# A fused scan and expert layer: statistics made ahead, a reordered end of the scan, and routing weights turned by VectorE and written by small DMAs

## The chip, the cores and the metric

The kernel runs on one core of a Trainium2 chip. The metric is the device time of one execution in microseconds, the median of several runs. Five engines work side by side, each with its own queue of instructions: TensorE (PE), VectorE (DVE), ScalarE (ACT), GpSimd (POOL) and SyncE (SP), which here only issues transfers.

## What is computed

Eight sequences of 512 tokens with 128 features pass through two blocks, each modulated by a condition c.

```python
mod = (silu(c) @ wmod)                      # sa, ca, ga, sb, cb, gb for each of the 8 sequences
h = layernorm(x) * (1 + ca) + sa
xn = layernorm(h) * ln_gamma + ln_beta
delta, B_t, gate = sigmoid(xn @ w_delta + b_delta), xn @ w_in + b_in, sigmoid(xn @ w_gate + b_gate)
hs[t] = tanh(hs[t-1] * delta[t] @ A + B_t[t])          # a scan over 512 tokens, 16 states
x = x + ga * ((hs @ C) * gate + h)
h = layernorm(x) * (1 + cb) + sb
scores = softmax(h @ classifier.T)                     # 32 routed experts and 8 zero experts
w = 2.5 * scores where (scores + bias) is in the top 6, else 0
out = h * sum(w[:, 32:]) + sum over 32 experts of w_e * ((silu(h @ Wg_e.T) * (h @ Wu_e.T)) @ Wd_e.T)
x = x + gb * out
```

## The kernel before

The work has three parts, and each engine's order is written out by hand with semaphores between the engines.

**Setup, 0 to about 48 us.** The eight sequences (batches) are loaded by sixteen DMAs, half of each from SP's queue and half from ScalarE's. For each batch there are two norms. For the first, VectorE takes statistics (`spread`, four bn_stats, L859, and `moments`, four bn_aggr, L866), GpSimd makes the reciprocal deviation (`rstd`, L487 to L492), and ScalarE normalises (`first`, L654). VectorE then applies scale (L911) and shift (L921) and takes the statistics of the second norm, whose normalisation is ScalarE's `second` (L662), but VectorE's for the last batch (L962). VectorE's `step` interleaves the second norm of one batch with the first norm's statistics two batches ahead. TensorE transposes the result (L1383), ScalarE applies gamma and beta (L668), TensorE projects (L1365) and makes three of the gates ahead (`hold_gate`). Before all that VectorE splits the gate's bias in three bf16 parts and mixes them into a three-row tile `bg_rows` (L870 to L882). A chain of small operations on the modulation (L893 to L902) lies between the first statistics and the first scale.

**Scan, about 48 to 78 us.** The scan runs as 24 steps (three sweeps of eight, over 64 segments side by side). A step is a seed matmul, a matmul with A (L1459), a tanh (L719) and a product with delta (L1001). Beside it TensorE transposes the expert weights and makes the gates (`side`), and GpSimd builds the residuals. After the last step a matmul carries a verdict (L1467): if the segments have not settled, a longer loop runs. VectorE finishes the first batch's x1 and its statistics, GpSimd its rstd, VectorE its z (L1254).

**Experts, from about 86 us.** For each batch c a stage of 16 expert pairs p. For a pair TensorE makes gate, up and down products of three matmuls each; the down product follows five pairs behind (LAG), and the weighing on VectorE (`weigh`, L1200) two behind (LEAD). `take_up` (L1179) multiplies silu(gate) by up; ScalarE and GpSimd split the weighed product in a high and a low part (L774, L590). The up product of pair p waits for the weighing of pair p - 4, and the first down product of a stage for `leave_down` (L1166). Between the pairs lies the preparation of the next batches: at pair 0 the transposes of z, at 3 the logits, at 4 to 9 on VectorE the choice of experts, at 11 the turning of the routing weights. For this TensorE transposes `weight` (L1520), ScalarE copies the result to `weight_t` (L769), SP writes its 33 rows to DRAM (`kept_w`, L416) and reads them back broadcast to 64 partitions in four groups (L433). Row 0 is the zero experts' sum, read as `zero_rep` (L437) and used by `zero_experts` (L1155, L1158) at pair 4 of its stage (14 in the first).

## Time and profile before

| what | us |
|---|---|
| median of three runs | 385.24 (384.89 to 386.86) |
| the profiled execution's own time | 385.85 |
| its span, first to last instruction | 384.1 |
| TensorE busy in the span | 364.5 |
| VectorE busy | 283.1 |
| GpSimd busy | 250.8 |
| ScalarE busy | 247.1 |

The profile is of one execution. Its span is shorter than its time by 1.75 us, which lie before the first and behind the last instruction. Matmuls overlap in the pipeline, so TensorE's busy time is not a measure of peak work. The idle time of an engine costs something only where the chain of work passes through it.

### The profile page before, as it was taken

Reading aid. Unit: us, or ns where it says so; the run is one execution under the profiler, and the core shown is the slowest. Engines: PE = TensorE matmul, PEld = TensorE weight load, DVE = VectorE, ACT = ScalarE, POOL = GpSimd, SP = SyncE. Lnnn points to the kernel's source line nnn. Section 1 sums busy time; section 2 is a strip of 40 time slices with the busy share of each in tenths; the row PEclk is TensorE's granted clock in tenths of the full one; section 3 lists DMA queues with packets and bytes.
Section 4 is the critical chain, followed back from the end, with each engine's and each line's share of the span. In section 5 each row is a group of like instructions: output and inputs, shape, how many; then the busy total and the mean of one; then the engine's idle time right before and its main releaser. Section 6 shows DMA issues by size and latency. Waiting matters only on the chain.

```text
span 384.1 us, 6177 instructions
## 1 busy us (share of the span) xinstructions
PE 364.5 (95%) x1754; PEld 285.4 (74%) x1754; DVE 283.1 (74%) x770; ACT 247.1 (64%) x469; POOL 250.8 (65%) x287
## 2 busy tenths in 40 slices
PE   8369999989999999999999999999999999999995
PEld 5244587766868878878888888888878887888883
DVE  5898467466799669676966895598669866967663
ACT  4799766456947675857686577647575757655551
POOL 4687866537968666765766586568656856666562
PEclk9859999999999999999999999999999999999999
DMA  7792000000786951892399039914971695189401
GB/s 224 150 191 42 1 2 0 2 2 14 201 177 156 211 107 34 203 213 51 68 222 208 18 85 222 181 28 106 216 152 29 162 210 102 34 198 212 85 0 30
DMA packets 27627, 43.70 MB, mean 114 GB/s; under 512 B 2813, under 2 KB 8128, under 8 KB 27592
## 3 DMA queue, kind: packets, MB, share of 16 engines
q1 hardware_dynamic: 26856, 42.10, 52.2%
q10 hardware_dynamic: 736, 1.18, 1.0%
q8 instruction: 15, 0.25, 0.3%
q14 instruction: 20, 0.16, 0.2%
HBM read 40.64 MB, written 2.64 MB: 113 GB/s over the span
## 4 chain that ended last, share of the span: by engine, by line
PE 82%; ACT 5%; DVE 3%; issue 2%; POOL 1%; POOLq 0%; DVEq 0%; ACTq 0%
PE bank L1524 23%; PE bank L1526 22%; PE bank L1525 22%; ACT xn_all L662 2%; PE bank L1459 2%; PE bank L1508 2%; PE bank L1407 2%; ACT h_all L654 2%; PE bank L1429 1%; PE bank L1435 1%; PE bank L1412 1%; PE bank L1520 1%; PE bank L1365 1%; PE bank L1544 1%; PE bank L1500 1%
## 5 line engine op out<-in xcount | busy, mean ns | idle before, releaser
L590 POOL TENSOR_TENSOR act_lo<-gu_raw,act_hi 128x512 fp32r<-128x512 f32 x127 | 164.7, 1304 | 89.6 <-ACT act_hi L774 82.4
L1179 DVE TENSOR_TENSOR bank<-gu_raw,bank 128x512 f32<-128x512 f32 x125 | 86.2, 691 | 62.5 <-ACT gu_raw L781 34.8
L774 ACT ACTIVATE act_hi<-gu_raw 128x512 fp32r<-128x512 f32 x128 | 80.4, 628 | 55.2 <-DVE gu_raw L1200 45.3
L781 ACT ACTIVATE gu_raw<-bank 128x512 f32<-128x512 f32 x128 | 75.2, 588 | 45.4 <-PE bank L1526 45.2
L1524 PE MATMUL bank<-h_hi,w_hi 128*128 128x512 f32 x254 | 103.6, 408 | 0.7 <-DVE gu_raw L1200 0.6
L1526 PE MATMUL bank<-h_hi,w_lo 128*128 128x512 f32 x254 | 100.7, 396 | 0.0
L1525 PE MATMUL bank<-h_lo,w_hi 128*128 128x512 f32 x254 | 100.5, 396 | 0.0
L1524 PEld LDWEIGHTS bank<-h_hi,w_hi 128*128 128x128 f32 x254 | 47.9, 188 | 13.2 <-DVE gu_raw L1200 1.6
L1526 PEld LDWEIGHTS bank<-h_hi,w_lo 128*128 128x128 f32 x254 | 47.8, 188 | 11.4
L1525 PEld LDWEIGHTS bank<-h_lo,w_hi 128*128 128x128 f32 x254 | 47.8, 188 | 9.8
L1524 PE MATMUL bank<-act_hi,w_hi 128*128 128x512 f32 x128 | 51.1, 399 | 0.1
L1526 PE MATMUL bank<-act_hi,w_lo 128*128 128x512 f32 x128 | 50.6, 396 | 0.0
L1525 PE MATMUL bank<-act_lo,w_hi 128*128 128x512 f32 x128 | 50.6, 395 | 0.0
L1524 PEld LDWEIGHTS bank<-act_hi,w_hi 128*128 128x128 f32 x128 | 24.0, 188 | 8.7 <-DVE gu_raw L1166 2.6
L1525 PEld LDWEIGHTS bank<-act_lo,w_hi 128*128 128x128 f32 x128 | 24.1, 188 | 5.5
L1526 PEld LDWEIGHTS bank<-act_hi,w_lo 128*128 128x128 f32 x128 | 24.0, 188 | 5.5
L1200 DVE TENSOR_TENSOR gu_raw<-bank,route_own 128x512 f32<-128x512 f32 x32 | 21.8, 683 | 0.0
L1200 DVE TENSOR_TENSOR gu_raw<-bank,rows_room 128x512 f32<-128x512 f32 x32 | 21.7, 679 | 0.0
L1200 DVE TENSOR_TENSOR gu_raw<-bank,scan_in 128x512 f32<-128x512 f32 x32 | 21.6, 676 | 0.0
L1200 DVE TENSOR_TENSOR gu_raw<-bank,x_all 128x512 f32<-128x512 f32 x29 | 19.8, 682 | 0.0
L490 POOL TENSOR_TENSOR rs<-ve,minus_half 128x4 f32<-128x4 f32 x16 | 16.1, 1008 | 1.3
L523 POOL TENSOR_TENSOR h_all<-h_all,rows_room 128x256 f32<-128x256 f32 (+1 forms) x14 | 11.3, 805 | 7.1 <-DVE h_in L1001 5.8
(197 smaller groups left out, 510.1 us busy)
## 6 DMA issues: line engine op xcount, KB each, us to landing
scan_in<-kept_w SPq DMA_DIRECT2D x16, 512.0 KB, 13.1
route_own<-kept_w SPq DMA_DIRECT2D x16, 512.0 KB, 14.0
x_all<-kept_w SPq DMA_DIRECT2D x14, 512.0 KB, 6.0
rows_room<-kept_w SPq DMA_DIRECT2D x14, 512.0 KB, 9.8
gu_raw<-_L_ffn_gate_up_proj_dram SPq DMA_DIRECT2D x4, 512.0 KB, 9.6
rows_room<-kept_w SPq DMA_DIRECT2D x8, 256.0 KB, 7.5
out_dram<-dn_raw SPq DMA_DIRECT2D x15, 128.0 KB, 2.3
x_all<-in_L_attn_x_dram ACTq DMA_DIRECT2D x8, 128.0 KB, 4.8
```

The lines of the kernel that those rows point to most:

```text
L490: g.tensor_tensor(rs[:, norm, par, :], ve[:, norm, par, :], minus_half[:, :], ALU.pow).then_inc(powed, 1)
L523: g.tensor_tensor(h_all[part], h_all[part], row(R_GA, b)[:, 0:cols // P, :], ALU.mult).then_inc(res_chain, 1)
L590: g.tensor_tensor(act_lo[:, p % 4, :], act4[:, p % 4, :], act_hi[:, p % 4, :].bitcast(F32), ALU.subtract).then_inc(lo_done, 1)
L654: done = a.activation(h_all[:, b, j, :], x_all[:, b, j, :], ACT.Identity, bias=mr[:, 0, par, j:j + 1], scale=rs[:, 0, par, j:j + 1])
L662: done = a.activation(xn_all[:, b, j * P:(j + 1) * P], h_all[:, b, j, :], ACT.Identity, bias=mr[:, 1, par, j:j + 1], scale=rs[:, 1, par, j ...
L774: a.activation(act_hi[:, slot, :], act4[:, slot, :], ACT.Identity).then_inc(hi_done, 1)
L781: a.activation(silu_g[:, q % 3, :], bank[:, GATE_B[p % 2], :], ACT.Silu).then_inc(silu_done, 1)
L1179: v.tensor_tensor(bank[:, UP_B[p % 4], :], silu_g[:, q % 3, :], bank[:, UP_B[p % 4], :], ALU.mult).then_inc(gated_done, 1)
L1200: v.tensor_tensor(act4[:, p % 4, :], bank[:, UP_B[p % 4], :], route_w[p // GROUP][:, p % GROUP, :], ALU.mult).then_inc(act_done, 1)
L1524: mm(dst, w_hi[:, which, pair, :], hi, start=first, stop=False)
L1525: mm(dst, w_hi[:, which, pair, :], lo, start=False, stop=False)
L1526: return mm(dst, w_lo[:, which, pair, :], hi, start=False, stop=last)
```

## The change

In the setup VectorE makes the first norm's statistics of three batches ahead (`AHEAD`), before the modulation chain, and each batch has its own semaphore. The two norms' statistics are no longer interleaved: a `step` is scale, shift, statistics, aggregates, and a `look_ahead` follows it. The three bias parts are no longer mixed by VectorE but put into `bg_rows` by three DMAs from SP. At the start of the scan half of the last held gate is made behind the seed, and two warm matmuls go. Of the last batch's residual, one product and one sum move from the scan to a place behind the first rstd on GpSimd. After the scan the verdict's matmul comes ahead of the left gates, one bn_stats ahead of the verdict's copy, and the first batch's z ahead of the second batch's x1. In the expert part, from the second batch on, the routing weights are turned by VectorE in blocks of 32 x 32 into `weight_turned` and written to `kept_w` by four DMAs; the zero row is written by a fifth, behind the first group's reads, element by element, and read behind the third group. `zero_experts` goes from pair 4 to pair 10. The semaphore waits follow.

```diff
@@ sync queue (SP)
             sp.dma_start(route_bias_sb[:, :], route_bias.unsqueeze(0).broadcast_to([P, E_T])).then_inc(in_late, 16)
+            sp.wait_ge(bg_split, 1)
+            for part in range(3):
+                sp.dma_start(bg_rows[part:part + 1, :], bg_part[part:part + 1, part, :]).then_inc(bg_done, 16)
...
-                sp.wait_ge(weight_t_done, n + 1)
-                sp.dma_start(kept_w[par], weight_t).then_inc(weight_kept, 16)
-                sp.wait_ge(weight_kept, (n + 1) * 16)
+                if n == 0:
+                    sp.wait_ge(weight_t_done, 1)
+                    sp.dma_start(kept_w[par], weight_t).then_inc(weight_kept, 16)
+                else:
+                    sp.wait_ge(weight_done, n + 1)
+                    for quad in range(P // QUAD):
+                        to = kept_w[par, 1:1 + E_R, :].rearrange("e (j q t) -> q e j t", j=NT, q=P // QUAD)[quad]
+                        sp.dma_start(to, weight_turned[quad * QUAD:(quad + 1) * QUAD, :, :]).then_inc(weight_kept, 16)
+                sp.wait_ge(weight_kept, kept(n))
...
-                    if g == (0 if n else 2):
+                    if n and g == 0:
+                        sp.dma_start(kept_w[par, 0, :].rearrange("(j t) -> t j", j=NT), weight[:, :, 0],
+                                     allow_slow_non_contiguous=True).then_inc(zero_kept, 16)
+                    if g == 2:
+                        wait(sp, zero_kept, 16 * n)
                         wait(sp, zero_done, n)
                         sp.dma_start(zero_rep, kept_w[par, 0:1, :].broadcast_to([P, 512])).then_inc(in_zero, 16)
@@ GpSimd
             pool.wait_ge(res_done, RES_IN_SCAN)
             prepare_rstd(0)
+            pool.wait_ge(z_done, 1)
+            residual(B - 1, 256, 256)
+            residual_add(B - 1, 0, 256)
             prepare_lo(0, 0)
@@ ScalarE
-                    if has_next and p == 11:
-                        prepare_weights(c + 1)
@@ VectorE, setup
-            dve.wait_ge(pool_const, N_SETUP_CONST)
+            def step(b, par):
+
+                dve.wait_ge(z1_done, b + 1)
+                v.scalar_tensor_tensor(out=h_all[:, b, :, :], in0=row(R_CA1, b), scalar=1.0, in1=h_all[:, b, :, :],
+                                       op0=ALU.add, op1=ALU.mult).then_inc(h_chain, 1)
+                dve.wait_ge(h_chain, b + 1)
+                v.tensor_tensor(h_all[:, b, :, :], h_all[:, b, :, :], row(R_SA, b), ALU.add).then_inc(h_done, 1)
+                dve.wait_ge(h_done, b + 1)
+                spread(lambda j: h_all[:, b, j, :], stats2[:, par], spread2)
+                dve.wait_ge(spread2, b + 1)
+                wait(dve, shape2, b - 1)
+                moments(1, par, stats2, moments2)
+
+            def look_ahead(b, par):
+
+                dve.wait_ge(in_x[b], 16 * N_X)
+                spread(lambda j: x_all[:, b, j, :], stats1[:, par], spread1)
+                dve.wait_ge(spread1, b + 1)
+                wait(dve, shape1, b - 1)
+                moments(0, par, stats1, moments1)
...
-            chain(v.tensor_scalar_mul(bg_mix[:, :], bg_part[:, 0, :], ident[0:3, 0:1]))
-            chain(v.scalar_tensor_tensor(out=bg_mix[:, :], in0=bg_part[:, 1, :], scalar=ident[0:3, 1:2], in1=bg_mix[:, :],
-                                         op0=ALU.mult, op1=ALU.add))
-            v.scalar_tensor_tensor(out=bg_rows[:, :], in0=bg_part[:, 2, :], scalar=ident[0:3, 2:3], in1=bg_mix[:, :],
-                                   op0=ALU.mult, op1=ALU.add).then_inc(bg_done, 1)
...
+            v.tensor_copy(bg_part[:, 2, :], bg_rest[:, 1, :]).then_inc(bg_split, 1)
+            for b in range(AHEAD):
+                look_ahead(b, b % 2)
             dve.wait_ge(mod_mm, 1)
...
+            for b in range(B):
+                if b == 2:
+                    dve.wait_ge(rows_act, 4)
+                step(b, b % 2)
+                if b + AHEAD < B:
+                    look_ahead(b + AHEAD, (b + AHEAD) % 2)
@@ VectorE, behind the scan
             first_v(slice(2, 4), Y0_B[-1]).then_inc(v_done, 1)
+            dve.wait_ge(x1_part, 2)
+            first_stats(slice(1, 2))
             dve.wait_ge(verdict_mm, 1)
...
-            dve.wait_ge(x1_part, 2)
-            first_stats(slice(1, 2))
...
-            dve.wait_ge(res_done, RES_IN_SCAN)
-            dve.wait_ge(v_done, 2)
-            v.tensor_tensor(h_all[:, 1, :, :], v_t[:, :, :], h_all[:, 1, :, :], ALU.add).then_inc(x1_done, 1)
             dve.wait_ge(rstd3_done, 1)
             for j in range(NT):
                 done = v.tensor_scalar(z[:, j, :], x1_first[:, j, :], rs3[:, j:j + 1], mr3[:, j:j + 1], ALU.mult, ALU.add)
                 if j % 2:
                     done.then_inc(z_done if j == 3 else z_half, 1)
+            dve.wait_ge(res_done, RES_IN_SCAN)
+            dve.wait_ge(v_done, 2)
+            v.tensor_tensor(h_all[:, 1, :, :], v_t[:, :, :], h_all[:, 1, :, :], ALU.add).then_inc(x1_done, 1)
@@ VectorE, routing weights
+                if n > 0:
+                    dve.wait_ge(weight_kept, kept(n - 1))
+                    v.transpose(weight_turned[:, :, :], weight[:, :, 1:1 + E_R])
+                    wait(dve, zero_kept, 16 * (n - 1))
                 v.tensor_reduce(weight[:, :, 0], weight[:, :, 1 + E_R:1 + E_T], AX, ALU.add).then_inc(weight_done, 1)
...
-                    if p == (4 if has_prev else 14):
+                    if p == (10 if has_prev else 14):
                         zero_experts(c, par)
@@ TensorE
-            pe.wait_ge(bg_done, 1)
+            pe.wait_ge(bg_done, 48)
...
-            hold_gate(2)
-            keep_warm(bank[:, MISC[1], :], 1)
+            hold_gate(2, range(NT // 2))
...
             seed(by_group(bank[:, SCAN[0], 0:COLS]), drive4[:, :, 0, :], True).then_inc(step_mm, 1)
+            for j in range(NT // 2, NT):
+                done = mm(bank[:, HELD_B[2], j * P:(j + 1) * P], xn_all[:, 2, j * P:(j + 1) * P], wg_sb[:, :],
+                          start=False, stop=True, skip_group_check=True)
+            done.then_inc(held_mm, 1)
...
-                if n <= N_WEIGHTS:
+                elif n <= N_WEIGHTS:
                     keep_warm(bank[:, SCAN[n % 2], :], 1, 256)
...
+            pe.wait_ge(step_in, SWEEP_STEPS)
+            mm(bank[0:1, SCAN[0], 0:1], differ_p[:, :], ones_col[:, :], start=True, stop=True).then_inc(verdict_mm, 1)
             for n in LEFT:
                 side(n)
...
                     if has_prev and p == 8:
                         transpose_down(c - 1, c + 1, c + 3 if has_two else B)
-                    if has_next and p == 11:
-                        prepare_weights(c + 1)
```

## Rows read from the trace of the kernel before

**Rows 1.** The page's part 4: the chain that ended last, by engine, share of the span.
```profile
PE 82%; ACT 5%; DVE 3%; issue 2%; POOL 1%; POOLq 0%; DVEq 0%; ACTq 0%
```

**Rows 2.** Windows, one stage: us; busy PE, PEld, DVE, ACT, POOL; clock, DMA, GB/s.
```profile
122.15:158.20 36.05, 36.05 (x166) 28.99 (x165) 28.43 (x69) 24.23 (x43) 24.35 (x22) 1.00 0.63 134
```

**Rows 3.** The chain in order of time: start us, us, what.
```profile
149.52 0.44 PE bank L1520 x4
```

**Rows 4.** Timeline, VectorE: start us, us, engine, line, operation, count, [idle before, releaser].
```profile
5.90 0.27 DVE L878 TENSOR_SCALAR bg_mix<-bg_part,ident 3x128 f32<-3x128 bf16 x1
...
6.85 0.87 DVE L859 BATCH_NORM_STATS2 stats<-x_all 128x6 f32<-128x128 f32 x4
...
8.05 0.84 DVE L859 BATCH_NORM_STATS2 stats<-x_all 128x6 f32<-128x128 f32 x4
...
11.84 0.69 DVE L911 SCALAR_TENSOR_TENSOR h_all<-rows_room,h_all 128x512 f32<-128x512 f32 x1 [1.06 <-ACT h_all L654]
...
37.60 0.66 DVE L921 TENSOR_TENSOR h_all<-h_all,rows_room 128x512 f32<-128x512 f32 x1
```

**Rows 5.** Timeline, GpSimd and ScalarE, third batch's first normalisation.
```profile
14.40 0.20 POOL L487 TENSOR_TENSOR ve<-mv,eps 128x4 f32<-128x4 f32 x1 [2.68 <-DVE mv L866]
...
16.15 1.65 ACT L654 ACTIVATE h_all<-x_all,mr,rs 128x128 f32<-128x128 f32 x4 [2.27 <-POOL mr L492]
```

**Rows 6.** Timeline, from the last batch's normalisation to the first tanh.
```profile
41.65 1.12 DVE L962 TENSOR_SCALAR xn_all<-h_all,rs,mr 128x128 f32<-128x128 f32 x4 [1.18 <-POOL mr L492]
...
43.63 2.16 PE L1365 MATMUL bank<-xn_all,w_pad 128*128 128x512 f32 x4
...
46.67 0.69 ACT L700 ACTIVATE scan_in<-bank,small_rep 128x512 f32<-128x512 f32 x1 [0.42 <-DVE scan_in L968]
...
47.66 0.28 ACT L719 ACTIVATE H<-bank 128x128 f32<-128x128 f32 x1 [0.31 <-PE bank L1412]
```

**Rows 7.** Timeline behind the scan: VectorE, GpSimd, TensorE.
```profile
78.25 0.15 DVE L1037 CAST again<-bank 1x1 int32<-1x1 f32 x1 [0.55 <-PE bank L1467]
...
79.58 0.18 DVE L1093 BATCH_NORM_AGGREGATE mv<-stats 128x2 f32<-128x6 f32 x1 [0.27 <-DVE stats L984]
...
81.71 0.65 POOL L577 TENSOR_TENSOR mr<-nm,rs 128x4 f32<-128x4 f32 x1
...
79.47 2.92 PE L1407 MATMUL bank<-c_batch,H 128*128 128x128 f32 x24 [1.26 <-ACT xn_all L709]
...
83.14 0.86 PE L1615 MATMUL bank<-ident,x_all 128*128 128x128 f32 x4 [0.54 <-ACT x_all L812]
```

**Rows 8.** Timeline of a later stage, around up-product 14: VectorE, TensorE.
```profile
221.04 0.70 DVE L1179 TENSOR_TENSOR bank<-gu_raw,bank 128x512 f32<-128x512 f32 x1 [0.24 <-issue]
...
225.91 0.65 DVE L1200 TENSOR_TENSOR gu_raw<-bank,scan_in 128x512 f32<-128x512 f32 x1
...
227.65 0.40 PE L1524 MATMUL bank<-h_hi,w_hi 128*128 128x512 f32 x1
```

**Rows 9.** One line's summary (ns min/median/max), and groups by form (busy us, mean ns).
```profile
L1158 DVE SCALAR_TENSOR_TENSOR dn_raw<-x_all,now_gb,rows_room x8: 918/926/1590, 120.4 to 350.5; 128x512 f32<-128x512 f32 x8
...
L1005 DVE COPY ends<-H 128x128 f32<-128x128 f32 x1 | 0.2, 213 | 0.0
...
L1024 DVE TENSOR_TENSOR c_batch<-c_ga,own_batch 128x1024 f32<-128x1024 f32 x1 | 1.2, 1217 | 0.0
```

**Rows 10.** DMA issues (count, KB each, median us to landing); timelines of SP and VectorE.
```profile
x_all<-in_L_attn_x_dram ACTq DMA_DIRECT2D x8, 128.0 KB, 4.8
...
gb_col<-in_L_attn_ln_beta_dram SPq DMA_DIRECT2D x1, 0.5 KB, 4.9
...
x_all<-kept_w SPq DMA_DIRECT2D x14, 512.0 KB, 6.0
...
151.48 0.29 SPq L416 DMA_DIRECT2D kept_w<-wmod_sb  x1
...
162.99 0.68 DVE L1200 TENSOR_TENSOR gu_raw<-bank,x_all 128x512 f32<-128x512 f32 x1
```

More of the change, by code:

```diff
@@ L540, in _ @@
                 for half in range(2):
-                    step += 1
-                    pool.wait_ge(step_in, min(step, SWEEP_STEPS))
-                    residual(b, 256 * half, 256)
-                for half in range(2):
                     if b == B - 1 and half == 1:
@@ L547, in _ @@
                     step += 1
-                    pool.wait_ge(step_in, min(step, SWEEP_STEPS))
+                    pool.wait_ge(step_in, step)
+                    residual(b, 256 * half, 256)
+                for half in range(2):
+                    if b == B - 1:
+                        break
+                    step += 1
+                    pool.wait_ge(step_in, step)
                     residual_add(b, 256 * half, 256)
```

98 lines of the change are left out of this document (26 added, 72 removed).

## The prediction, made before the result was known

> **What bounds the kernel now.** The page's chain comes first: 82% of the span is TensorE's own [rows 1]. Then the windows by stage: in the middle stages TensorE is busy for the whole 36.05 us, VectorE for 28.4 and GpSimd for 24.4 [rows 2]. So from the second batch of the expert part on, a column that TensorE no longer has to do is time won, unless another engine's delay reaches it. The chain in order of time prices one such thing: the four transposes of the routing weights hold TensorE for 0.44 us [rows 3]. Last come the timelines. The first 48 us are no TensorE matter: ScalarE, VectorE and GpSimd hand batches to each other, and ScalarE stands idle 2.27 us before the third batch's normalisation because its statistics are made late [rows 5]. Behind the scan the order of a few VectorE instructions decides when the expert part starts [rows 7].
>
> **Part 1, early statistics.** Three instructions that mixed the gate bias's parts (from 5.90 on) go; the first statistics move from 6.85 to 5.9 [rows 4]. One look-ahead, four bn_stats and four aggregates, costs 1.20 (6.85 to 8.05, the next one's start) [rows 4]. The third now runs ahead of the modulation chain. That chain ended at 10.78 (the first scale, at 11.84, had idled 1.06); it will end at 10.78 - 0.95 + 1.20 = 11.0, and the first step starts there. A step is now scale 0.69 + 0.03, shift 0.66 + 0.03, statistics and aggregates 1.20 = 2.61 [rows 4]; I put the handovers of 0.03, which the other norm's work used to fill, at the gap that a dependent pair leaves here. The second norm of batch 0 then begins on ScalarE at 11.0 + 2.61 + 1.75 (GpSimd's part, 14.40 to 16.15) + 0.1 = 15.5 [rows 5]. From here VectorE is the longer path: 8 x 2.61 + 5 x 1.20 = 26.9 us from 11.0, so the last aggregate ends at 37.9. GpSimd adds 1.75 and a handover 0.1, and VectorE's share of the last batch (L962) starts at 39.8 against 41.65 [rows 6]: 1.9 us gained. ScalarE, which had the longer path, would carry its work from 15.5 to about 39.7, just inside.
> Two things pull at it. The third look-ahead is ready at 8.3; the half of batch 2 that ScalarE issues third, near 3.9, takes 4.8 to land [rows 10], 8.7: 0.4 lost, 0.8 at worst. Against that the last two projections no longer queue behind the one before (L962 ended at 42.77; its four transposes, 0.44 ahead of 43.63, began only at 43.19): 0.4 back. I take 1.9, bounds 0.9 and 2.4.
> The bias rows now come by three DMAs behind thirteen small ones on SP, at about 12.4 + 3 x 0.4; by the slowest landing of a small one, 4.9 us [rows 10], they are there at 18.5, and the matmul's first wait for them is at 15.5 + 1.6 = 17.1. A delay there of 1.4 us is covered: the first affine step is due on ScalarE only near 20.9. The expert weights on the same queue start 1.3 us later and are needed some 15 us after they land. Cost nothing; without the cover, up to 1.3.
>
> **Part 2, start of the scan.** Half of the last held gate and a warm matmul leave the place ahead of the seed, so it is drive and delta that set the first tanh. Delta ended at 46.67 + 0.69 = 47.36 and a tanh could have followed at once; it came at 47.66, since the seed stood behind the gate's matmuls [rows 6]: 0.25 gained after a handover. The moved matmuls (0.55) lie under that tanh. Bounds 0 and 0.6. The scan's own steps are TensorE's and keep their work.
>
> **Part 3, behind the scan.** The verdict's matmul goes ahead of the last gate and one bn_stats fills VectorE's 0.55 of idle time [rows 7]; the first aggregate then starts at about 79.05 instead of 79.58. The first batch's z no longer stands behind the second batch's x1, and GpSimd's last product, 0.65 beside that addition [rows 7], falls to 0.2, I judge, without it. z is due at 79.05 + 0.5 + 1.75 = 81.3 instead of 82.36, that product's end. What is late next is TensorE's three y products (2.93 from 79.47, about 0.3 earlier) and the copy behind them: its transposes start at about 82.4, not 83.14. I take 0.75, bounds 0.2 and 1.05. The two residual pieces moved to GpSimd behind z (2 x 0.73) end at 84.0, and the h2 low part that they now precede is not ready before 84.6.
>
> **Part 4, routing weights.** Seven of the eight transposes leave TensorE: 7 x 0.44 = 3.1 us. ScalarE loses its copy. VectorE gains a block transpose of 128 x 128. Its price is not in the trace: a copy of that size takes 0.21, the 1024-column operation 1.22 [rows 9]; it is nearest to the copy, I take 0.25. The zero-expert product moves from pair 4, where VectorE idled, to pair 10, inside its one stretch without a gap. Alone it is 0.92 to 1.59, the longer where a GpSimd instruction is under way [rows 9]; here it fits between two of them, with its scalar copy 0.8.
> The deadline is this: up-product 14 (TensorE 227.65) needs the weighing of pair 10, issued at 225.91, done at 226.6 [rows 8]. The slack of 1.05 shrinks by 0.44, as TensorE arrives earlier. VectorE is 0.25 + 0.8 later, less 0.24 that it idled before 221.04, and its aggregates wait for GpSimd's next low part: the weighing ends near 227.3 against 227.2. I take a stall of 0.1 in three stages and none in the two without the y product: 0.3. Bounds: none, or 1.2 + 1.6 against 0.6 of slack, 2.2 a stage in five.
> For SP the single write of 33 rows (issue 151.48) becomes four with 128-byte runs and, behind group 0, one of 512 single words. They need neither TensorE nor ScalarE, so that chain starts about 3 us earlier, at 148.4. Four issues at up to 0.6 and the slowest small landing, 4.9, put group 0's issue at 155.7 at worst; it lands 6.0 later at 161.7 and is used at 162.99 less 0.44 [rows 10]. Hidden. The zero row is used nearly a stage later than it was, also hidden.
> Here the Trainium skill (DMA: Bandwidth & Descriptors, rules for kernel authors) speaks against the change: a strided last dimension is cut into one descriptor per element. No row before has 512 of them. By that rule and any price per element the time stays as summed while the row's write ends before the zero row is fetched; past that it is the late-rows rival below. For the block transpose the skill (VectorE: DVE Perf Modes, the three transpose paths) states 311 ns for 128 x 128 bf16; by that the sum stays within 0.1 of mine.
>
> **The sum.** 1.9 + 0.25 + 0.75 + 3.1 - 0.3 = 5.7 off a span of 384.1. The profiled execution took 385.85, the runs' median is 385.24, so the forecast is 385.24 - 5.7 = 379.5, rounded to 379.6. A measurement of this kernel can tell about 0.5% (1.9 us) from no change.
>
> **Rivals.**
> *The burst gives the transposes back* (15%): the block transpose costs 0.7 and the product 1.6; each of five stages stalls about 0.6, 3.0 in all; 382.3. For it: VectorE has no gap there. Against: the placement between GpSimd's instructions.
> *The early statistics bring little* (13%): batch 2 lands late or the VectorE path of 3.81 a batch, which ScalarE's only just undercuts, picks up waits; the part gives 0.5; 380.9.
> *Slower, by VectorE's burst* (6%): transpose at 1.2, product with lock 1.75; pair 10's weighing ends 2.2 late in five stages, or more as ScalarE's and GpSimd's queues behind it slip; 11 us lost against 6.0 won, about 390. It decides from 1.2 a stage on.
> *Late rows* (5%): the 128-byte writes or the single words hold the rings so that group 0 or 1 comes after its weighing. From 0.9 us beyond the worst case above every further us costs seven times; at one such us, 379.6 + 7 = 386.6. For it: the many packets. Against: nothing else is under way on the rings then but the output of the batch before.
> *The order behind the scan changes nothing* (6%): the y products bound it; 380.4.
> My forecast's case, 378.4 to 380.7, has 55%. The range 378.2 to 382.8 holds it, the early-statistics and order rivals and most of the first. Faster by over 0.5% 0.86, within 0.06, slower 0.08.
>
> **What would show it.** L662's first four at 15.5 (18.2 now); the last L1365 near 43.7; the expert part's first product some 2.9 us earlier; 35.6 us a stage where 36.05 stands; no L1520 beyond four; no idle of TensorE at up-product 14. Wrong if a stage's length stays at 36.0, if TensorE waits for L1200 or a group's DMA, or if the last projection stays behind 45.

## The result, and the profile after

The changed kernel takes 383.25 us in the median of 20 executions (380.61 to 385.36), the kernel before 385.87 in 20 run beside them (384.65 to 386.88). The ratio is 0.9929, 95% interval 0.9913 to 0.9945: 0.7% faster, 2.6 us where 5.7 were forecast. The forecast range began at 378.2 and ended at 382.8; the time lies outside it. Of the 3.65 us between the forecast 379.6 and 383.25, 3.1 are gain that did not come; the rest is mostly the base, 385.24 in the median of three executions and 385.87 in that of twenty. The executions of the changed kernel lie 4.8 us apart, those of the one before 2.2, and that turned out to be a part of the story.

The profiled execution took 383.62 us with a span of 381.9, against 384.1 before. The page's head lines and chain:

```profile
span 381.9 us, 6123 instructions
PE 360.5 (94%) x1724; PEld 280.6 (73%) x1724; DVE 282.2 (74%) x774; ACT 244.2 (64%) x462; POOL 254.4 (67%) x287
DMA packets 35142, 43.68 MB, mean 114 GB/s; under 512 B 10560, under 2 KB 15875, under 8 KB 35108
PE 83%; POOL 6%; DVE 5%; issue 2%; ACT 2%; DMA 1%; ACTq 0%; POOLq 0%; DVEq 0%
```

TensorE's share of the chain is as it was, 82% [rows 1] and 83%. New are GpSimd's 6% and, among the packets, 10560 below 512 bytes, where the kernel before had 2813.

The windows give the time by stage, cut where the transposes of a batch's z begin (L1500 before, L1502 after; the columns after the window are its length, then busy time and instructions of each engine). First the kernel before, then the changed one:

```profile
96.08:124.24 28.16, 27.49 (x125) 21.71 (x124) 25.15 (x60) 20.36 (x36) 22.87 (x22) 1.00 0.76 175
124.24:160.28 36.04, 36.04 (x165) 28.98 (x164) 27.74 (x69) 24.12 (x44) 24.03 (x22) 1.00 0.63 134
196.31:233.24 36.93, 36.93 (x173) 29.92 (x172) 28.12 (x69) 23.71 (x42) 24.44 (x23) 1.00 0.62 130
307.10:384.10 77.00, 72.85 (x323) 57.68 (x321) 51.35 (x100) 40.70 (x71) 44.07 (x34) 1.00 0.52 109
```

```profile
95.09:122.84 27.75, 27.07 (x121) 21.34 (x120) 24.73 (x60) 19.26 (x34) 22.70 (x21) 1.00 0.71 172
122.84:158.69 35.85, 35.85 (x162) 28.52 (x160) 27.38 (x69) 23.79 (x43) 23.52 (x21) 1.00 0.74 146
194.56:231.06 36.50, 36.50 (x169) 29.54 (x168) 28.04 (x70) 23.70 (x43) 24.73 (x22) 1.00 0.60 127
304.06:381.90 77.84, 72.42 (x319) 57.27 (x317) 52.17 (x103) 41.48 (x71) 45.28 (x35) 0.99 0.58 108
```

Call them stage 0, stages 1 and 2 (one row for both), stages 3 to 5 (one row for three) and the rest. With the start of L958 (L962 before, the last batch's normalisation: 41.59 after, 41.65 before) the 2.2 us between the two spans split so:

| stretch | before | after | gained | forecast |
|---|---|---|---|---|
| to L958 | 41.65 | 41.59 | 0.06 | 1.9 |
| to the first transposes of z | 54.43 | 53.50 | 0.93 | 0.25 + 0.75 |
| stage 0 | 28.16 | 27.75 | 0.41 | 0.44 |
| stages 1 to 5 | 182.86 | 181.22 | 1.64 | 2.2 - 0.3 |
| the rest | 77.00 | 77.84 | -0.84 | 0.44 |

Two rows fail: the setup gains nothing, and the last stretch loses.

**Setup.** VectorE's timeline, the rows that answer to [rows 4] and [rows 6]:

```profile
5.90 0.85 DVE L885 BATCH_NORM_STATS2 stats<-x_all 128x6 f32<-128x128 f32 x4
9.33 0.87 DVE L885 BATCH_NORM_STATS2 stats<-x_all 128x6 f32<-128x128 f32 x4 [1.00 <-DMA x_all<-in_L_attn_x_dram]
11.98 0.68 DVE L902 SCALAR_TENSOR_TENSOR h_all<-rows_room,h_all 128x512 f32<-128x512 f32 x1
36.37 0.66 DVE L902 SCALAR_TENSOR_TENSOR h_all<-rows_room,h_all 128x512 f32<-128x512 f32 x1
38.72 0.38 DVE L892 BATCH_NORM_AGGREGATE mv<-stats 128x2 f32<-128x6 f32 x4
41.59 1.12 DVE L958 TENSOR_SCALAR xn_all<-h_all,rs,mr 128x128 f32<-128x128 f32 x4 [1.59 <-ACT xn_all L691]
```

The early statistics do start at 5.90, but the third look-ahead waits 1.00 us for batch 2, and the first scale stands at 11.98 where 11.0 was forecast (11.84 before). From there VectorE keeps the forecast pace: 27.1 us to the end of the last aggregates, where 26.9 were forecast. What comes behind it is slow. GpSimd's chains for late batches (the last one ends with the row at 40.70), a shift of VectorE beside one of them, and two normalisations of ScalarE:

```profile
31.90 0.64 POOL L512 TENSOR_TENSOR nm<-mv,minus_one 128x4 f32<-128x4 f32 x1
33.71 0.73 POOL L516 TENSOR_TENSOR mr<-nm,rs 128x4 f32<-128x4 f32 x1
34.40 0.19 POOL L511 TENSOR_TENSOR ve<-mv,eps 128x4 f32<-128x4 f32 x1
34.55 0.64 POOL L512 TENSOR_TENSOR nm<-mv,minus_one 128x4 f32<-128x4 f32 x1
36.35 0.73 POOL L516 TENSOR_TENSOR mr<-nm,rs 128x4 f32<-128x4 f32 x1
39.33 0.20 POOL L512 TENSOR_TENSOR nm<-mv,minus_one 128x4 f32<-128x4 f32 x1
40.70 0.20 POOL L516 TENSOR_TENSOR mr<-nm,rs 128x4 f32<-128x4 f32 x1
34.41 0.71 DVE L905 TENSOR_TENSOR h_all<-h_all,rows_room 128x512 f32<-128x512 f32 x1
37.12 1.65 ACT L691 ACTIVATE xn_all<-h_all,mr,rs 128x128 f32<-128x128 f32 x4 [1.00 <-POOL mr L516]
39.81 1.64 ACT L691 ACTIVATE xn_all<-h_all,mr,rs 128x128 f32<-128x128 f32 x4
```

An operation on four columns takes 0.20 us at 39.33 and 0.64 to 0.73 in the others. Each slow one lies beside VectorE's scale or shift (31.08, 31.77, 33.72, 34.41, 36.37), which read two operands from SBUF. The chain of one batch becomes 2.65 us instead of 1.75, GpSimd works almost without a gap from 29.9 on, and ScalarE idles 0.33 and 1.00 us for two of these chains. From 37.12 ScalarE has no gap until its normalisation of the last batch but one ends at 41.45. L958 waits for that instruction (its program waits for `z2_done` of B - 1 batches), the 1.59 us in its row. GpSimd's chain of the last batch itself was short and had ended at 40.90.

**Inside a stage.** The stretch around up-product 14 in stage 1 (VectorE, then TensorE's weight load):

```profile
146.27 0.31 DVE L1147 STREAM_TRANSPOSE weight_turned<-weight 128x128 f32<-128x128 f32 x1
148.01 0.75 DVE L1158 SCALAR_TENSOR_TENSOR dn_raw<-x_all,now_gb,rows_room 128x512 f32<-128x512 f32 x1
151.33 0.81 DVE L1090 COPY now_mod<-modt 128x2 f32<-128x2 f32 x1
152.28 0.65 DVE L1200 TENSOR_TENSOR gu_raw<-bank,scan_in 128x512 f32<-128x512 f32 x1
152.99 0.19 PEld L1521 LDWEIGHTS bank<-h_hi,w_hi 128*128 128x128 f32 x1 [0.41 <-DVE gu_raw L1200]
```

TensorE's product follows its neighbour by 0.37 and is followed after 0.34 where 0.23 is the pace: a stop of 0.25 us, in stages 1 and 2 (weight loads at 152.99 and 188.84). The block transpose takes 0.31, the moved product 0.75.

**The rest.** In stage 6 the rows of group 0 come late. SyncE's queue, VectorE's wait, and TensorE's wait for the instruction that frees the down product's bank (`leave_down`):

```profile
295.81 1.28 SPq L453 DMA_DIRECT2D x_all<-kept_w  x2
297.13 0.61 SPq L456 DMA_DIRECT2D kept_w<-weight  x1
311.22 0.33 SPq L461 DMA_DIRECT2D rows_room<-kept_w  x1
311.11 0.69 DVE L1200 TENSOR_TENSOR gu_raw<-bank,x_all 128x512 f32<-128x512 f32 x1 [4.26 <-DMA x_all<-kept_w]
316.24 0.50 PE L1521 MATMUL bank<-act_hi,w_hi 128*128 128x512 f32 x1 [0.92 <-DVE gu_raw L1166]
```

```profile
x_all<-kept_w SPq DMA_DIRECT2D x14, 512.0 KB, 6.1
kept_w<-weight SPq DMA_DIRECT2D x7, 2.0 KB, 13.0
```

Group 0 was issued at 295.81 and is there at 311.1, 15.3 us later, where 6.1 is the median. What was issued right behind it is the zero row: 2 KB in 512 words of four bytes, 13.0 us to landing. Before, 6.0 was the median too [rows 10], and VectorE waited for no group. Here it waited three times (2.94, 3.27 and 4.26 us); only the longest reached TensorE, for 0.92 us.

### The profile page after: what moved, and what is told of

Same layout as the page of the kernel before. It is cut to its first block, busy times and chain, and to the rows that moved or that the text cites. A ratio compares the mean times of both kernels' runs of the same rounds, so it can differ in the third digit from the quotient of the medians.

```text
span 381.9 us, 6123 instructions
## 1 busy us (share of the span) xinstructions
PE 360.5 (94%) x1724; PEld 280.6 (73%) x1724; DVE 282.2 (74%) x774; ACT 244.2 (64%) x462; POOL 254.4 (67%) x287
## 2 busy tenths in 40 slices
DMA packets 35142, 43.68 MB, mean 114 GB/s; under 512 B 10560, under 2 KB 15875, under 8 KB 35108
## 4 chain that ended last, share of the span: by engine, by line
PE 83%; POOL 6%; DVE 5%; issue 2%; ACT 2%; DMA 1%; ACTq 0%; POOLq 0%; DVEq 0%
PE bank L1521 23%; PE bank L1523 22%; PE bank L1522 22%; POOL rs L514 3%; PE bank L1463 2%; PE bank L1510 2%; PE bank L1407 2%; DMA x_all<-in_L_attn_x_dram 1%; PE bank L1429 1%; PE bank L1435 1%; PE bank L1412 1%; POOL nm L512 1%; PE bank L1365 1%; POOL mr L516 1%; DVE gu_raw L1200 1%
## 5 line engine op out<-in xcount | busy, mean ns | idle before, releaser
L1200 DVE TENSOR_TENSOR gu_raw<-bank,x_all 128x512 f32<-128x512 f32 x29 | 19.8, 684 | 10.5 <-DMA x_all<-kept_w 10.5
L1200 DVE TENSOR_TENSOR gu_raw<-bank,route_own 128x512 f32<-128x512 f32 x32 | 21.8, 684 | 0.0
L1200 DVE TENSOR_TENSOR gu_raw<-bank,rows_room 128x512 f32<-128x512 f32 x32 | 21.8, 680 | 0.0
L1200 DVE TENSOR_TENSOR gu_raw<-bank,scan_in 128x512 f32<-128x512 f32 x32 | 21.7, 677 | 0.0
```

What stands on the lines that cost most here:

```text
L1200: v.tensor_tensor(act4[:, p % 4, :], bank[:, UP_B[p % 4], :], route_w[p // GROUP][:, p % GROUP, :], ALU.mult).then_inc(act_done, 1)
```

## Experiments

All medians are of five rounds, ratios are to the kernel before, which ran beside each, with a 95% interval. e1 to e4, e5 to e8, e9 to e12 and e13 to e16 ran at different times; the medians of the kernel before were 385.94, 385.98, 385.88 and 385.98. "z" is the start of the first transposes of z.

### Where each half went

e1, the zero row from one partition. What is written is the first batch's row, so this kernel leaves out the zero experts' weights of the later batches:

```diff
-                        sp.dma_start(kept_w[par, 0, :].rearrange("(j t) -> t j", j=NT), weight[:, :, 0], ...
+                        sp.dma_start(kept_w[par, 0:1, :], weight_t[0:1, :]).then_inc(zero_kept, 16)
```

> The changed kernel, but the zero row of stages 1 to 7 is written from the first row of weight_t (2 KB in one partition) instead of from column 0 of weight in 512 single words; its values are those of stage 0. Theory A (the 512 single words hold up the transfers behind them, above all the rows of group 0): the row lands in about 3 us instead of a median of 13.0 us, the waits of 2.9 to 4.3 us of L1200 for group 0 are gone, and the kernel is 0.8 to 1.8 us faster than the changed one, near 381.9 us. Theory B (the single words lie beside everything, and the rows of group 0 are late for the 512 pieces of 128 B or by chance): within 0.3 us of the changed kernel, and the waits stay.

Measured: 382.12 us, 0.9909 (0.9885 to 0.9933). No wait of L1200 for group 0 is left in its trace, and the rest is 76.86 us where the changed kernel's had 77.84. Theory A holds in its trace. The medians alone, 1.1 us apart, would not show it: the intervals of the two ratios overlap, and e3 below, which keeps the single words, has the same median. In the seven profiles with these words (the changed kernel, e3 to e7, e10) VectorE waits for group 0 each time, for up to 5.52 us, but TensorE behind it in four only (the changed kernel, e5, e6, e10).

e2, the expert part of before (spread_weights, prepare_weights and the zero product as they were):

```diff
-                    if p == (10 if has_prev else 14):
+                    if p == (4 if has_prev else 14):
...
+                    if has_next and p == 11:
+                        prepare_weights(c + 1)
```

> The changed kernel with the expert part of the kernel before: routing weights turned by TensorE and written by ScalarE, one DMA of 33 rows, zero product at p = 4. What it takes more than the changed kernel is what the new routing weights are worth, what it takes less than the kernel before is what the early part is worth. My prediction's terms: it loses 2.8 us against the changed kernel and keeps 2.9 us against the one before. By the profiles as read now: the early part keeps about 1.0 us (transposes of z at 95.25 instead of 96.25), the new routing weights 1.2 to 2.0 us. A rival: the new routing weights are worth nothing, all of the gain is early, and it is level with the changed kernel.

Measured: 384.4 us, 0.9951 (0.9928 to 0.9973). Its z is at 94.98, its stages 1 and 3 have 36.04 and 36.92 us. So the early part alone is worth 1.5 us by the medians, 1.9 by the ratio, where 2.9 were forecast, and the routing weights, by the two ratios, 0.9 where 2.8 were; these two intervals overlap, so 0.9 is not a sharp number.

e3, the third load first:

```diff
-            for b in range(2):
+            for b in range(3):
                 act.dma_start(x_all[HALF:P, b, :, :], x_halves[b, 1]).then_inc(in_x[b], 16)
```

> The changed kernel, with ScalarE issuing its half of batch 2 of x together with batches 0 and 1, ahead of the first Silu, not behind the Sigmoid. Theory A (the third look-ahead waits 1.0 us for this load and pushes the modulation chain and the first scale): the first scale starts at about 11.0 instead of 11.98, ScalarE's first second-norm product at 15.6 instead of 16.55; if nothing later takes it back, 0.9 us faster. Theory B (ScalarE's own 3.8 us per batch and GpSimd's slowed reciprocal square roots set the last batches): the early events move by 0.9 us, the last normalised batch L958 by no more than 0.3 us, and the time by less than 0.3 us.

Measured: 382.17 us, 0.9896 (0.9871 to 0.9921). The wait for batch 2 is gone, but the third issue pushed ScalarE's Silu back by 0.64 us and with it the first scale, to 11.46 instead of 11.98. L958 stands at 41.06: 0.52 earlier at the start, 0.53 at the end. In the e1 trace the load happened to land early; there the first scale is at 11.06 and L958 at 40.65, 0.92 and 0.94 earlier. Theory B is refuted: what the start loses, the end loses. It was right that ScalarE sets the last batches, but ScalarE itself starts later by what the start loses.

e4, no second input. For batches 5 to 7 this kernel leaves out the first norm's scale and shift; bn_stats, which read one operand, stand in their place:

```diff
+                if b >= 5:
+                    for j in range(3):
+                        last = v.bn_stats(junk[:, 0, j, :], h_all[:, b, j, :])
+                    last.then_inc(h_chain, 1)
... (three more for the shift; for the other batches scale and shift as they were)
```

> The changed kernel, but for batches 5 to 7 the scale and the shift of the first norm (both with two inputs in SBUF) are left out and three bn_stats each of about the same length (0.65 us) stand in their place. Theory A (GpSimd's small operations are held up while VectorE reads two SBUF inputs): nm takes 0.20 instead of 0.64 us and mr 0.20 instead of 0.73 us in the last four square-root chains, the chain takes 1.75 instead of 2.1 to 2.7 us, L958 starts 0.9 to 1.5 us earlier than 41.59, and the kernel is about 1 us faster. Theory B (GpSimd is slow for another reason, as its own queue of waits): nm and mr stay at 0.6 to 0.7 us and the time does not move.

Measured: 381.15 us, 0.9875 (0.985 to 0.99). GpSimd's chain for a late batch in its trace:

```profile
32.76 0.20 POOL L512 TENSOR_TENSOR ve<-mv,eps 128x4 f32<-128x4 f32 x1 [0.39 <-DVE mv L893]
32.91 0.20 POOL L513 TENSOR_TENSOR nm<-mv,minus_one 128x4 f32<-128x4 f32 x1
33.19 1.01 POOL L515 TENSOR_TENSOR rs<-ve,minus_half 128x4 f32<-128x4 f32 x1
34.27 0.20 POOL L517 TENSOR_TENSOR mr<-nm,rs 128x4 f32<-128x4 f32 x1
```

Four operations, 1.7 us, and GpSimd now waits for VectorE. L958 waits for GpSimd's last chain (0.99 us), no longer for ScalarE. In this execution the first scale was at 10.89 and L958 at 39.76, which are the forecast's 11.0 and 39.8. Against e1 the first scale is 0.17 and L958 0.89 earlier: the hold-up costs 0.7 us.

The Trainium skill has this rule (SBUF — State Buffer, section "SBUF: two separate sides"): VectorE and GpSimd share a pair of ports, and a VectorE instruction with two SBUF inputs and a GpSimd instruction that reads SBUF exclude each other, the later one waiting for the whole of the earlier. The trace agrees: 0.64 and 0.73 instead of 0.20 us.

### Mending

e5, no small copy:

```diff
-                    if j == 0:
-                        v.tensor_copy(now_mod[:, :], modt[:, SB_:CB1 + 1, n])
...
-                             bias=now_mod[:, 0:1], scale=now_mod[:, 1:2]).then_inc(h2t_done, 1)
+                             bias=modt[:, SB_, n:n + 1], scale=modt[:, CB1, n:n + 1]).then_inc(h2t_done, 1)
```

> The changed kernel without the copy of two columns of modt to now_mod between VectorE's aggregates; ScalarE reads the two columns from modt itself. The copy takes 0.81 us in the changed kernel where it stands beside a GpSimd product and 0.14 us where it doesn't. Theory A (TensorE's stop of 0.25 us ahead of up-product 14 in stages 1, 2 and 6 comes of VectorE's chain, and this copy, held up by GpSimd, is the last straw): L1200 ahead of it is done 0.6 us earlier, the three stops are gone, stages 1 and 2 take 35.6 instead of 35.85 us, 0.5 to 0.75 us in all. Theory B (the stop comes from the four transposes moved or from a load of weights): stages stay at 35.85.

Measured: 380.08 us, 0.9841 (0.9814 to 0.9868). Stages 1 and 2 take 35.45 and 35.46 us, 0.40 less each. The copy was indeed what pushed the weighing over the edge. Over stages 1 to 5 it gave back 0.81 us, against the 0.5 to 0.75 expected. The median fell by 3.2, far more. In the profile 0.82 of that is a start that waited less for batch 2, and 1.24 is stage 0, of which more under e8.

e6, third look late:

```diff
-            for b in range(AHEAD):
+            for b in range(AHEAD - 1):
                 look_ahead(b, b % 2)
... (the modulation chain, to ga_done)
+            look_ahead(AHEAD - 1, (AHEAD - 1) % 2)
```

> The changed kernel, but the third look-ahead stands behind the modulation chain. Theory A (the load of batch 2 is what held up the start, and every tenth of it reaches the end of the setup, as the runs with the first scale at 11.06 and 11.46 showed): first scale at 10.8 to 11.0 whatever the load does, L958 at 40.4 to 40.6 instead of 41.59, z's first transposes near 94.0, about 1 us faster than the changed kernel where its load is late, 0.5 us in the median. Theory B (the early landing in those runs was a coincidence and the end is set by ScalarE): L958 stays above 41.3.

Measured: 382.76 us, 0.9916 (0.9886 to 0.9945): 0.5 us less in the median, as expected, but the intervals overlap, and 380.69 to 385.91 between executions. In the profiled one the first scale is at 11.47, later than expected, since VectorE waited 0.35 us for TensorE's product of the modulation; L958 is at 41.06 and z at 96.01, 54.95 us after it where 53.5 is usual. The difference is in the row of the y products. Below, for e6 and then for the changed kernel, are that row and the window over it, whose column behind the engines' busy times is the granted clock:

```profile
78.39 4.54 PE L1408 MATMUL bank<-c_batch,H 128*128 128x128 f32 x24 [0.59 <-ACT xn_all L738]
```

```profile
78.39:82.77 4.38, 4.38 (x24) 4.37 (x25) 2.75 (x11) 1.93 (x3) 2.08 (x5) 0.61 0.00 0
```

```profile
78.92 2.92 PE L1407 MATMUL bank<-c_batch,H 128*128 128x128 f32 x24 [0.59 <-ACT xn_all L738]
```

```profile
78.92:81.80 2.88, 2.88 (x25) 2.74 (x25) 1.55 (x8) 1.93 (x3) 1.58 (x4) 1.00 0.00 0
```

A mean of 0.61 means that part of these 24 products ran at the lower clock, 1.2 GHz, and cost 1.6 us. Ahead of them TensorE had idled 0.59 us in both. Four of all 18 profiles show it (e6, e9, e12, e16); e12 is the kernel before but for one copy, so it comes without the change too.

e7, the old order behind the scan; so too the verdict's matmul and the second bn_stats:

```diff
+            dve.wait_ge(res_done, RES_IN_SCAN)
+            dve.wait_ge(v_done, 2)
+            v.tensor_tensor(h_all[:, 1, :, :], v_t[:, :, :], h_all[:, 1, :, :], ALU.add).then_inc(x1_done, 1)
             dve.wait_ge(rstd3_done, 1)
```

> The changed kernel with the order behind the scan put back: the verdict's matmul behind the left-over gates, the second bn_stats behind the first batch's x1, and the second batch's x1 ahead of the first batch's z. My prediction's term says 0.75 us slower than the changed kernel (bounds 0.2 and 1.05); the profile of the changed kernel, 0.9: first transposes of z near 96.0 where the setup ends at 41.6. The rival says that this order brings nothing: within 0.2 us.

Measured: 383.53 us, 0.9938 (0.9916 to 0.996). From L958 to z 54.40 instead of 53.50 us, 0.90.

e8, three mended: e5 and e6, and

```diff
+                    if has_next and p == 10:
+                        dve.wait_ge(weight_done, c + 2)
+                        wait(dve, zero_kept, 16 * c)
+                        v.transpose(zero_turned[:, :, :], weight[:, :, 0:E_R]).then_inc(zero_turned_done, 1)
...
+                        sp.dma_start(kept_w[par, 0, :].rearrange("(j q t) -> q j t", j=NT, q=P // QUAD),
+                                     zero_turned[0:P:QUAD, :, :]).then_inc(zero_kept, 16)
```

> The changed kernel with three things mended: no small copy, the third look-ahead behind the modulation chain, and the zero row turned on VectorE as well (a second block transpose of 0.3 us, behind the zero product) and so written in 16 pieces of 128 B instead of 512 single words. If the losses found so far add up: 1.0 us at the start, 0.75 us of stops at up-product 14 (less if the second block transpose takes it back), and 0 to 0.8 us of late rows of group 0: 1.5 to 2.5 us faster than the changed kernel, near 381 us. If the second transpose brings the stops back, 1.0 to 1.5 us.

Measured: 378.77 us, 0.981 (0.9788 to 0.9833), 4.5 us faster than the changed kernel and the fastest of all, and its five executions lie between 378.57 and 378.83. That is more than the three losses summed to. In the profile the start gave 1.1, stages 1 to 5 1.2 and the rest 1.4 us, where 1.0, 0.75 and 0.8 had been the most expected. A further 1.2 are in stage 0, which takes 26.58 us here, 27.75 in the changed kernel. One addition of VectorE and one product of GpSimd begin together there, a meeting that either can lose; first the changed kernel, then e7, in whose profile stage 0 took 26.62:

```profile
104.78 1.46 DVE L1114 TENSOR_TENSOR biased<-score,route_bias_sb 128x160 f32<-128x160 f32 x1
104.77 1.29 POOL L616 TENSOR_TENSOR act_lo<-gu_raw,act_hi 128x512 fp32r<-128x512 f32 x1 [0.20 <-ACT act_hi L802]
107.90 0.19 PEld L1521 LDWEIGHTS bank<-h_hi,w_hi 128*128 128x128 f32 x1 [0.55 <-DVE gu_raw L1200]
```

```profile
104.77 0.33 DVE L1114 TENSOR_TENSOR biased<-score,route_bias_sb 128x160 f32<-128x160 f32 x1
104.77 1.48 POOL L616 TENSOR_TENSOR act_lo<-gu_raw,act_hi 128x512 fp32r<-128x512 f32 x1 [0.21 <-ACT act_hi L802]
```

A hundredth of a microsecond seems to decide which of them waits for the other. Where it is VectorE, its addition takes 1.46 instead of 0.33, TensorE waits (at 107.90; e8 has no such wait), and 1.1 to 1.2 us are lost. Among the first ten profiles VectorE lost in six, in the kernel before and the changed one too.

### The mended kernel as a quiet base

e9 to e11 change e8, which did not run again beside them; so do e13, e14 and e16 further on.

e9, a memset of 64 columns ahead of that addition:

```diff
+                if n == 1:
+                    v.memset(spare[:, :], 0.0)
                 mark(v.tensor_tensor(biased[:, :, 0:E_T], score[:, :, :],
```

> The kernel with three things mended (378.8 us, all five runs within 0.3 us), with one small memset of VectorE (64 columns, about 0.1 us) ahead of the addition of the routing bias in stage 0. There VectorE's addition and GpSimd's act_lo start within 0.03 us of each other. Where VectorE was first it took 0.33 us and stage 0 26.5 us; where GpSimd was first 1.46 us and 27.75 us. Theory A (who is first decides, and the loser waits for the other's whole instruction): the addition takes 1.4 us in every run, stage 0 27.7 us, the kernel 1.2 us slower, near 380.0, and still with a small spread. Theory B (another cause, and the two times went together by chance): the addition keeps 0.33 us and the kernel is slower by no more than 0.1 us.

Measured: 380.35 us (378.86 to 381.11), 0.9841 (0.9814 to 0.9868). In the trace it went as in theory B: the addition took 0.26 us and GpSimd's product, begun 0.07 us earlier, 1.48; stage 0 kept 26.54 us. But the kernel was 1.6 us slower in the median, which neither theory has. The memset did not hand the first place to GpSimd. The profiled execution's extra time is a late first load of x (VectorE waited 0.91 us for it; first scale at 11.92) and the lower clock behind the scan.

e10, e8 with the zero row in single words again, as in the changed kernel (the second block transpose and its DMA left out):

> The kernel with three things mended, but the zero row again in 512 single words. Theory A (the words make the rows of group 0 late by a time that differs from run to run): VectorE waits 2 to 4 us for group 0 in some stages, 0.3 to 1.3 us slower than with packed rows (379.1 to 380.1) and a spread of over 1 us where it was 0.3. Theory B (the words are hidden): within 0.2 us of 378.8, perhaps 0.3 us faster for want of the second block transpose.

Measured: 381.17 us (380.18 to 383.95), 0.9888 (0.9855 to 0.9921), 2.4 us slower than e8, more than expected. Its profile waits 3.24, 1.82 and 5.52 us for group 0, and behind the longest TensorE stops for 1.3 us at one place; its rest takes 78.74 us, e8's 76.46. e11, run beside it with packed rows, has 379.09. So the words cost more here than the 1.0 us of the profiles of the changed kernel and e1; that a tighter kernel is the reason is my reading.

e11, e8 with e6's edit taken back:

> The kernel with three things mended, but the third look-ahead again ahead of the modulation chain, where it waits for the load of batch 2. Theory A (this load lands between 8.2 and 9.3 us and its lateness reaches the end): between level and 1.0 us slower, median 0.4 us slower (379.2), spread near 1 us. Theory B: no difference and no spread, since other work of the setup takes it up.

Measured: 379.09 us (378.84 to 380.65), 0.9833 (0.9806 to 0.986). The median is 0.3 us up, near theory A's 0.4, though the intervals overlap, and the executions spread over 1.8 us; the profiled execution waited 0.62 us for batch 2 and has L958 at 41.20 where e8 has 40.48.

e12, the kernel before with e5's edit:

> The kernel before, without the small copy of two columns (ScalarE reads them from modt). In the kernel before TensorE never stops for VectorE inside stages 1 to 5. Theory A (the copy costs only where the change made VectorE tight): within 0.3 us of the kernel before. Theory B (a gain of its own that has nothing to do with the change): 0.7 us faster or more.

Measured: 385.07 us, 0.998 (0.9965 to 0.9995). Its stages 1 to 5 are 0.06 us shorter in the mean, together 0.3; in its profile VectorE's addition was the first one (stage 0 26.98 instead of 28.16), so part of the 0.8 us may be that. Inside the stages the copy costs mainly where the change had made VectorE late.

### What was left open

e13 and e14, two bn_stats (0.54 us, result unused) ahead of the addition or, e14, behind it:

```diff
+                if n == 1:
+                    for j in range(2):
+                        v.bn_stats(spare[:, j, :], ex[:, :, :].rearrange("p j e -> p (j e)"))
                 mark(v.tensor_tensor(biased[:, :, 0:E_T], score[:, :, :],
```

> The kernel with three things mended, with two bn_stats (some 0.45 us in all, their result unused) ahead of the addition of the routing bias in stage 0. Theory A (VectorE's addition, with two inputs in SBUF, waits for the whole of a GpSimd product that has begun): the addition now stands 0.4 us behind the start of GpSimd's act_lo, ends with it and takes about 1.0 us instead of 0.33, act_lo takes 1.29 instead of 1.48, stage 0 grows by about 1.2 us. Theory B (0.45 us of work, no more): the addition takes 0.33 us, stage 0 grows by 0 to 0.45 us.

> The same two bn_stats behind the addition. By theory A the addition keeps 0.33 us and act_lo 1.48, stage 0 grows by 0 to 0.45 us, and the kernel is 0.7 us or more faster than with the bn_stats ahead. By theory B the two kernels are level within 0.1 us.

Measured: 381.7 us (0.9903, 0.9882 to 0.9925) and 381.96 us (0.9898, 0.9882 to 0.9915). With the work ahead, VectorE meets a GpSimd product that has begun:

```profile
104.02 1.32 POOL L620 TENSOR_TENSOR act_lo<-gu_raw,act_hi 128x512 fp32r<-128x512 f32 x1 [0.16 <-ACT act_hi L806]
104.55 0.98 DVE L1120 TENSOR_TENSOR biased<-score,route_bias_sb 128x160 f32<-128x160 f32 x1
```

0.98 us where 1.0 was expected, and stage 0 took 27.81, 1.23 more than e8's. That VectorE waits for GpSimd's whole instruction, and that TensorE pays for it, is shown. The control failed: with the work behind, the addition, begun 0.04 us after GpSimd's product, took 1.45 us in that profile, so it lost the meeting too. Stage 0 took 28.26 us, and the two kernels came out level. Both also lose some 1.2 us behind stage 0 against e8's profile, where nothing was added; the cause of that is open. What decides a meeting as close as this one is not settled either.

One thing was not tested by itself: whether taking out the small copy tips the meeting. With the copy in the kernel VectorE came first in two of eight profiles (e4, e7), without it in seven of nine (not in e14 and e15; e13 is left out, since there the meeting was moved). It would account for a part of e5's 3.2 us and for e8's small spread, and then the meeting is not all chance.

e15, e5's and e6's edits together with e2's:

> The kernel with the third look-ahead behind the modulation chain and without the small copy, but with the expert part of the kernel before (weights turned by TensorE, one DMA of 33 rows). Against the mended kernel (378.8 us) it tells what the routing weights are worth when their zero row is packed. The prediction's term: 3.1 us of transposes and no stall, so 381.9. By the stage lengths (0.44, 0.41 to 0.57 a stage, the last one 0.5) 2.9 to 3.2 us, 381.7 to 382.0. A rival (TensorE's transposes were hidden and the gain was the other part's): under 1 us.

Measured: 383.12 us, 0.9932 (0.9912 to 0.9952), 4.35 us slower than e8. Its profile lost the meeting in stage 0 (addition 1.47 us), some 1.2 of it. Stages 1 to 5 take 0.46 to 0.53 us more than e8's and the rest 0.7. The 3.15 us that remain of the medians' difference are what was expected, 2.9 to 3.2, if the median execution lost the meeting as well: with the zero row packed and the copy gone, turning the routing weights on VectorE is then worth the forecast's 3.1.

e16, e8 with e7's edit:

> The kernel with three things mended and the order behind the scan of the kernel before. The prediction's term says 0.75 us (0.2 to 1.05) slower than 378.8; the trace of the run with that order alone put back, from the last normalised batch to the first transposes of z 54.40 instead of 53.45 us, says 0.95: 379.7. The rival: within 0.2 us.

Measured: 380.2 us (379.77 to 380.63), 0.985 (0.9831 to 0.9869), 1.4 us slower than e8. The profiled execution had the clock at 0.79 from 77 to 85; the fastest execution, 1.0 slower than e8's median, fits the 0.90 to 0.95 expected from e7's trace.

## Why the prediction was wrong

**Early statistics: forecast 1.9, found 0.06 in the profile.** This is the step that failed, at two places. "0.4 lost, 0.8 at worst" for the load of batch 2: it was 1.00 in the profile, nothing (e1), 0.2 (e5) or 0.6 (e11) in others, and e1, e3 and e11 show that it reaches the end undiminished. And the path to L958: the forecast took it through VectorE's last aggregate and GpSimd's 1.75, with ScalarE done at "about 39.7, just inside". GpSimd's last chain did take about that (39.18 to 40.90), but ScalarE was not inside. It ended at 41.45, and L958 waited for it. What made ScalarE late were GpSimd's chains of the batches before: the new order puts scale and shift right behind the aggregates, so beside these chains, and they became 2.65, where the forecast had read 1.75 with bn_stats beside them. The loss by that is 0.7 us (e4 against e1). Without it and without a late load the forecast's times come out to 0.1 us: 10.89 and 39.76 in e4. The rival "the early statistics bring little" had 13% and named the right place with half the mechanism.

**Start of the scan: forecast 0.25.** The first recurrence product (L1463) is at 48.28 where it was 48.39, 0.05 of it more than L958's own gain. The first tanh did come earlier, at 47.20 instead of 47.66, but VectorE's product behind it only at 47.94 instead of 48.05. So the step "delta sets the first tanh" held and its gain did not pass on; why, the rows do not settle.

**Behind the scan: forecast 0.75, found 0.93 with the start of the scan,** 0.90 by e7 alone. By its steps: first aggregate forecast at 79.05, found at 79.03; z 81.3 and 81.40; its transposes 82.4 and 82.14, of which 0.11 come from ahead of the scan. This part was right in its steps and 0.15 us short in its size.

**Routing weights: forecast 3.1 - 0.3.** The prices were right: block transpose 0.25 forecast and 0.31 found, zero product with its scalar 0.8 and 0.9. The stages where TensorE is not stopped became 0.43 us shorter; 0.44 was the price read for the four transposes [rows 3]. The stop at up-product 14 was forecast at the right place but "in three stages", with none in those without the y product; it came in just those, 0.25 each, and went with the small copy (e5), which takes 0.81 us there beside a GpSimd product (about 0.87 in the kernel before, where TensorE did not stop for it). That it came there because TensorE reaches the product earlier is my reading. In e1 the whole from z on is worth 2.25 us (285.77 against 288.02), 0.55 under the term. A sign of being wrong that the prediction named was there: TensorE waited for L1200, and once, behind a late group, for `leave_down`.

**"Hidden", of the rows.** The write of the zero row is hidden, the rows of group 0 are not. The bound let group 0 wait for what is ahead of it in the queue. It was what stood behind it that made it late. Late rows were a rival at 5%, priced at seven times the excess; what happened is smaller and irregular, 1.0 us in the profile (77.84 against e1's 76.86) and 2.4 in the median of e10. The Trainium skill's rule that was weighed there (DMA: Bandwidth & Descriptors, rules for kernel authors), one descriptor per element, fits the trace: of the 7515 packets more than before, 3682 go in e1, about the 7 x 512 words. It spoke against the change at the right spot, and I let the median landing of other transfers answer it.

**The sum.** (385.24 less 5.7 is 379.5; the forecast was put at 379.6.) Of 5.7 us, an execution with nothing against it keeps 1.0 (setup, as in e1) + 0.93 + 2.25 = 4.2, and 1.2 more if VectorE comes first in stage 0: 385.85 - 4.2 - 1.2 = 380.5, and the fastest of 20 is 380.61. With load, rows, meeting and clock all against it: 383.62 + 1.6 = 385.2, and the slowest is 385.36. The forecast summed one execution's best course; the median has some of these accidents in it. How often each comes no trace shows, and the kernel before has the meeting and the clock among its own.

## What to carry to other kernels

A duration holds with its neighbour. When a step is moved, read which two-operand instructions of VectorE lie beside GpSimd's in the new order, not only how long each is. A transfer of many tiny pieces is judged by what is in flight around it, ahead of it too; packing it (here a second block transpose of 0.3 us) gave back 2.4 us and most of the spread where the other two mends were in, but in e1, without them, the spread stayed at 2.2. And a change that leaves the fastest execution much faster and the median little has put waits on events that vary: compare the executions' spread before the sum.

## What the runs showed of the hardware that was not expected

- A copy of 128x2 takes 0.14 us alone and 0.81 to 0.88 beside a GpSimd product of 1.3 us; an addition of 128x160 0.33 or 1.46; GpSimd's 128x4 operations 0.20, or 0.64 and 0.73 beside VectorE's two-input ones.
- 512 words of four bytes take 13.0 us to land in the median and can stretch a 512 KB transfer issued just before them from 6.1 to 15.3 us.
- The granted clock fell in the burst of 24 small products behind the scan in four of 18 profiles (0.61 in one), which cost 1.6 us there.
- Where VectorE's and GpSimd's instructions start within 0.04 us of each other either may wait for the other, and it is worth 1.2 us here.
